# Head attention in a four-layer gated transformer kernel: score products issued for one unit and one PSUM bank at a time, in another place of TensorE's order

### What does this kernel compute?

```python
def attention(q_in, kv_in):                      # 32 x 64 x 128 each
    q, k, v = (heads(t @ W + b) for ...)         # 16 heads, width 8
    scores = einsum('bhqd,bhkd->bhqk', q, k) / sqrt(8)
    scores = where(mask, scores, -big)           # not in layer 1
    probs = softmax(scores, axis=-1)
    ctx = einsum('bhqk,bhkd->bqhd', probs, v).reshape(B, T, D)
    return ctx @ Wo + bo
...
x = x + tanh(g_xattn[l]) * xattn_l(layernorm(x), ctx_1024)
x = x + tanh(g_ffn[l]) * ffn_l(layernorm(x))     # 8 experts, top 2 or top 1, in layers 1 to 3
```

### Which lines change?

The score products are issued for one unit (one bank of each stream) at a time instead of for a round (both banks). The scores of unit 0 come ahead of the loop; those of unit 2j+1 stand at the head of round j and those of unit 2j+2 after `weigh(2j-1)` and ahead of the transposes of unit 2j; from unit 2 on each waits for one subtraction, that of the unit two before it. With one row group for each stream in a step, four products can run side by side where eight could. The warming products after the transposes of even units (three each, in rounds 0, 1 and 3) are gone. On VectorE the wait for the transposes of unit k-2 (which read the same half of `probs`) moves from ahead of the maximum to ahead of the subtraction.

```diff
-            def scores(tile, pair):
-                if tile + pair == 0:
+            def scores(k):
+                tile, pair, g = k // 4, k // 2 % 2, k % 2
+                S = (SA, SB)[g]
+                if k == 0:
                     pe.wait_ge(*c.next("k_heads"))
...
-                else:
-                    pe.wait_ge(*c.next("shifted"))
+                elif k > 1:
                     pe.wait_ge(*c.next("shifted"))
                 if mask is not None:
-                    for S in (SA, SB):
-                        pe.matmul(S[:, :].rearrange("p (m h k) -> p m h k", m=2, h=4), identb[:, :],
-                                  mask(tile).unsqueeze(2).to_broadcast([P, 2, 4, SEQ]), start=True, stop=False,
-                                  skip_group_check=True)
-                yield
-                first = 64 * pair ^ 32 * s.turned
+                    pe.matmul(S[:, :].rearrange("p (m h k) -> p m h k", m=2, h=4), identb[:, :],
+                              mask(tile).unsqueeze(2).to_broadcast([P, 2, 4, SEQ]), start=True, stop=False,
+                              skip_group_check=True)
+                yield
+                first = (64 * pair ^ 32 * s.turned) + 32 * g
+                r = slice(first, first + 32)
                 for i in range(2):
-                    for g, b2 in np.ndindex(2, 2):
-                        r = slice(first + 32 * g, first + 32 * g + 32)
+                    for b2 in range(2):
                         b = BT * tile + 2 * i + b2
-                        mm = pe.matmul((SA, SB)[g][b2 * SEQ:(b2 + 1) * SEQ, i * T:(i + 1) * T],
-                                       qT[r, b * SEQ:(b + 1) * SEQ], s.k4[r, :, b, :], start=mask is None, stop=True,
-                                       skip_group_check=True)
-                        if i == 1 and b2 == 1:
-                            mm.then_inc(*c.give("scores"))
+                        mm = pe.matmul(S[b2 * SEQ:(b2 + 1) * SEQ, i * T:(i + 1) * T], qT[r, b * SEQ:(b + 1) * SEQ],
+                                       s.k4[r, :, b, :], start=mask is None, stop=True, skip_group_check=True)
+                    if i == 1:
+                        mm.then_inc(*c.give("scores"))
                     yield
...
+            yield from scores(0)
             for j in range(ROUNDS + 1):
                 if j < ROUNDS:
-                    yield from scores(j // 2, j % 2)
+                    yield from scores(2 * j + 1)
                 else:
                     yield from idle(3)
...
                     keep_warm(s, WARM_HEADS[1])
                     weigh(2 * j - 1)
                 yield
+                if j < ROUNDS - 1:
+                    yield from scores(2 * j + 2)
+                else:
+                    yield from idle(3)
                 if j < ROUNDS:
                     transposes(2 * j)
-                    if j != 2:
-                        keep_warm(s, WARM_HEADS[2])
                 yield
...
             def maximum(k):
                 dve.wait_ge(*c.next("scores"))
+                link(c, dve.tensor_reduce(s.mx[:, k % 2, :], by_head((s.SA, s.SB)[k % 2][:, :]), AX.X, ALU.max))
+
+            def shifted(k):
                 if k >= 2:
                     dve.wait_ge(*c.next("probsT"))
-                link(c, dve.tensor_reduce(s.mx[:, k % 2, :], by_head((s.SA, s.SB)[k % 2][:, :]), AX.X, ALU.max))
-
-            def shifted(k):
                 dve.tensor_tensor(by_head(s.probs[:, k % 2, :]), by_head((s.SA, s.SB)[k % 2][:, :]),
```

### What does the profiler show before the change?

How to read it: one execution, slowest core, us unless ns; L and a number is a source line. 1 busy time by engine, 2 the same in 40 slices (tenths; PEclk the granted TensorE clock), 3 DMA queues, 4 the chain that set the end, 5 groups by cost and what they waited for, 6 DMA issues and landing times.

```text
span 1234.7 us, 25843 instructions
## 1 busy us (share of the span) xinstructions
PE 1058.6 (86%) x10082; PEld 887.1 (72%) x10082; DVE 690.3 (56%) x1560; ACT 464.4 (38%) x1005; POOL 344.3 (28%) x312
## 2 busy tenths in 40 slices
PE   5998878988789988988896988979699889889794
PEld 4666766766679986877475777857699857867783
DVE  3734744537556747583663757466566546345462
ACT  2643625436333333332351233435233245154231
POOL 1021035020250733412122521221514272331422
PEclk9998977989989999999896989889799989589797
DMA  9100001000062340000000000000123130010132
GB/s 339 53 1 1 2 1 52 2 1 2 4 200 67 91 181 13 13 1 1 1 2 5 29 20 1 1 1 2 39 76 93 45 131 8 1 36 2 36 88 74
DMA packets 54038, 52.99 MB, mean 43 GB/s; under 512 B 6816, under 2 KB 49312, under 8 KB 53024
## 3 DMA queue, kind: packets, MB, share of 16 engines
q1 hardware_dynamic: 48800, 40.85, 10.2%
q0 software_dynamic: 5120, 10.50, 2.8%
HBM read 34.02 MB, written 17.30 MB: 42 GB/s over the span
## 4 chain that ended last, share of the span: by engine, by line
PE 72%; DVE 16%; POOL 5%; issue 4%; ACT 2%; DMA 1%; SPq 1%; DVEq 0%; POOLq 0%
PE bank L1568 12%; PE bank L1580 7%; PE bank L509 5%; PE bank L498 5%; PE bank L327 5%; PE bank L290 5%; PE bank L307 4%; PE bank L485 3%; POOL small L365 3%; PE bank L836 2%; DVE probs L1020 2%; PE bank L318 2%; PE bank L908 2%; PE bank L476 2%; DVE mx L1016 2%
## 5 line engine op out<-in xcount | busy, mean ns | idle before, releaser
L365 POOL TENSOR_TENSOR small<-small,neghalf 128x4 f32<-128x4 f32 x56 | 56.6, 1019 | 475.1 <-DVE small L387 320.0
L1568 PE MATMUL bank<-xTs,qx 128*128 128x128 f32 x1160 | 160.2, 286 | 10.1 <-DVE qx L1639 6.6
L1568 PEld LDWEIGHTS bank<-xTs,qx 128*128 128x128 f32 x1160 | 143.9, 197 | 22.4 <-issue 17.0
L1254 POOL DMA_INDIRECT yg<-ybuf,posi x80 | 78.6, 983 | 182.3 <-DMA ybuf<-otx 155.8
L663 DVE TENSOR_REDUCE mx<-bank 128x8 f32<-128x512 f32 x128 | 88.1, 689 | 59.6 <-PE bank L485 57.4
L1580 PE MATMUL bank<-wmoe,otx 128*128 x764 | 106.2, 276 | 4.6 <-DVE otx L1668 3.2
L580 ACT ACTIVATE probsT<-bank 128x512 f32<-128x512 f32 x128 | 73.5, 597 | 82.5 <-PE bank L498 79.5
L498 PE MATMUL bank<-csb,probs 128*128 128x128 f32 x512 | 80.7, 289 | 22.9 <-ACT probs L584 22.9
L1580 PEld LDWEIGHTS bank<-wmoe,otx 128*128 128x128 f32 x764 | 95.0, 192 | 5.8 <-issue 5.7
L1228 POOL DMA_INDIRECT xbuf<-rows,posi x80 | 79.9, 999 | 65.6 <-DVE ebi L1215 35.3
L290 PE MATMUL bank<-warm_x,warm_w 128*128 128x224 bf16 x588 | 96.0, 272 | 0.0
(11 more groups left out here) (266 smaller groups left out, 1944.8 us busy)
## 6 DMA issues: line engine op xcount, KB each, us to landing
ybuf<-otx SPq DMA_DIRECT2D x122, 64.0 KB
xblk<-xbuf SPq DMA_DIRECT2D x26, 256.0 KB
wmoe<-in_w_moe SPq DMA_DIRECT2D x3, 2048.0 KB, 10.1
wmoe<-in_w_moe SPq DMA_DIRECT2D x1, 3072.0 KB, 11.2
xbuf<-otx SPq DMA_DIRECT2D x2, 1472.0 KB, 20.4
wmoe<-in_w_moe SPq DMA_DIRECT2D x1, 1536.0 KB, 14.5
xbuf<-rows,posi POOLq DMA_INDIRECT x80, 2.2
yg<-ybuf,posi POOLq DMA_INDIRECT x80
```

Of the source, the lines that this page charges most:

```text
L365: g.tensor_tensor(s.col(1)[:, at:at + PC], s.col(0)[:, at:at + PC], neghalf[:, 0:PC], ALU.pow)\
L1254: nc.gpsimd.indirect_dma_start(yg[:, p % 2, k, i, :], None, ybuf[g].ap(), bass.IndirectOffsetOnAxis(ap=posi[g][:, j:j + 1], axis=0)).then_ ...
L1568: mm = pe.matmul(U[half][:, ch * P:(ch + 1) * P], w[:, 0:P], xTs[:, na % 3, :], start=True, stop=True)
```

### How fast was the old version?

| what | value |
|---|---|
| time, median of 3 runs (lowest to highest) | 1241.44 us (1232.58 to 1243.58) |
| span of the profiled execution | 1234.7 us |
| TensorE busy | 1058.6 us, 86% |
| VectorE busy | 690.3 us, 56% |
| ScalarE busy | 464.4 us, 38% |
| chain that ended last: TensorE's share | 72% |
| L485, score products: instructions, busy | 1024, 36.9 us |
| L290, warming products: instructions, busy | 588, 96.0 us |
| L498, transposes: TensorE idle before them, for ScalarE's exponential | 22.9 us in 8 waits |
| L663, maximum: VectorE idle before it, for the score products | 57.4 us in 30 waits |

### Did it help?

The kernel now needs 3.1% more time.

| | before | after |
|---|---|---|
| time, median of 4 runs (lowest to highest) | 1239.58 us (1232.58 to 1243.58) | 1276.28 us (1273.74 to 1281.02) |
| ratio, 95% interval | | 1.0314 (1.0271 to 1.0357) |
| span of the profiled execution | 1234.7 us | 1273.0 us |
| mean granted clock of TensorE, share of 2.4 GHz | 0.904 | 0.876 |
| warming products, instructions and busy | 588, 96.0 us | 444, 75.3 us |

The kernel became 3.1% slower. Half of TensorE's idle time ahead of these products is gone, the warming products are fewer, and yet the span is 38.3 us longer. The profile shows one execution of each kernel; the other executions agree with it in the clock, whose mean was 0.871 to 0.877 in the four runs after the change and 0.895 to 0.909 in 26 runs of the kernel before.

The account below looks back on a forecast made before the run. TensorE was taken to set the time inside a heads stage. Scores +28, warming products -14, idle time -15 and half clock -5 gave -6 us, from a median of 1241 to about 1234 us, range 1219 to 1250.

Parts of the forecast that it names:

- the last term of the sum: Start of each heads stage: a shorter gap may spare the half clock, counted at half of 10 us, so 5 us gained.
- The gap: Start of all eight heads stages: TensorE's wait of 2.87 us was expected to become about 1 us of idle time.
- The warming products: Heads stages: nine fewer warming products for each call, 144 in all, at 0.29 us for three, 14 us saved.
- The score products: Rounds of the heads stages: four abreast instead of eight adds 0.7 to 1.05 us a round, 28 us taken over 32 rounds.
- The idle time: Start of the eight heads stages: later units' scores run while VectorE works on the first, 15 us of TensorE idle time saved.

### Why was the prediction wrong?

**What decided the outcome.** The kernel became 3.1% slower because TensorE ran at half clock (1.2 GHz) for 104 us of the eight attention stages, against 22 us before. The same steps took 1.76 to 1.87 times as long at half clock as at full, so 43 to 47% of the 82 us more, some 37 us, were lost, and the span grew by 38. Shown by one run: 116 products that nobody reads were added to the kernel after the change at the gaps ahead of the slow stretches, with the scores left as the change had made them. In the two stages without a mask they filled the gap, from 2.85 to 0.25 us; in the two of layer 2 TensorE still idled for 2.5 us and the clock fell, but they brought it back before the first scores. The half clock in the stages fell to 10 us and the time to 1242.7 us, within 0.7% of the kernel before the change.

**The step that failed** is the last term of the sum, that a shorter gap might spare the half clock, worth 5 us gained. It was some 37 us lost. Three things were wrong in it:

- The gap was taken to shrink in all eight stages (four places with this attention, two stages each; those of layer 1, the second and fourth, have no mask). In the six with a mask the wait behind the first scores fell from 2.87 to about 0.9 us or less. In the two without a mask no mask product separates the first two units, their scores run together in 1.15 us, and TensorE waits 2.85 us as before. The diff shows this: the mask product stands behind an `if`.
- In layer 2 (the fifth and sixth stage) the gap that counts is another one: TensorE waits for the value blocks ahead of the first scores, 3.04 us before the change and 3.26 after. Behind it the half clock lasted 26 us in each stage after the change. The prediction did not look there.
- The warming products were priced as time only, 14 us saved. Their removal also decides how long a lowered clock stays low. Taken out of the old order alone, they raised the half clock in the stages from 22 to 65 us and left the time where it was (ratio 1.0003). Put back into the new order, they cut it from 104 to 49 us and the span from 1273.0 to 1258.7 us, their own 14 us of work included. So both the missing products and the new order lengthen the slow stretch, the products more.

On the way in which work moves the clock, the Trainium skill, "TensorE: Matmul & The Clock Gate", section "What's actually happening", says that "the default state is throttled, and activity releases the throttle". The run with products at the gaps agrees: where they filled the gap the clock stayed up, and in layer 2, where it had fallen, it was back after 3.4 us of them. But the trace after the change also has a stretch, from 128 to 146 us, in which TensorE was busy almost without a break and the granted clock stayed at 0.50.

**The score products** were mis-sized only a little. The prediction added 28 us. The rows give 32 rounds at 2 x 1.02 instead of 1.05 us, less some 2 us for the two first rounds without a mask, so about 30. The reason it gave, four abreast instead of eight, has to be put more exactly: with both banks' scores in one stretch, but issued bank by bank, a round still took 1.15 us and the kernel 1238.2 us. Where nothing stood between the first two units after the change, they too took 1.15 us together. The cost comes with other work standing between the two units: that neither can then fill the part of the array that the other leaves free is the likely reading. The Trainium skill, "TensorE: Matmul & The Clock Gate", section "The mechanism", says that tiles in different row groups overlap. The rows agree: 1.15 us for the products of both banks against 1.02 for those of one.

**The idle time** came out as forecast: 15 us were expected to go, and TensorE's idle time in the eight stages fell from 26.1 to 11.7 us, by 14.4. That is in part luck, as it went elsewhere than thought: the six stages with a mask gained 12.7 us, the two without only 1.7. In layer 2 TensorE idled for only 0.3 us a stage because it was slow itself; at full clock, in the run with products at the gaps, it was 1.1.

**The sum with measured terms**: half clock +37, idle time -14, scores +30, warming products -14, together +39; the eight stages grew by 42.4 us, so 3 us stay unexplained, and the rest of the span shrank by 4. Without the first term the change is about a trade of equals, and the run with products at the gaps comes near that (ratio 1.0031).

What stays open: in the third and eighth stage (layers 0 and 3), which issue the same kinds of products as the fifth and sixth, the half clock lasted 3.5 us after the change and not 26. Why the same mix won the clock back soon there and late here, no run tells. Nor does one tell what in the warming products brought the clock back sooner than the rounds did.

### What carries over to other kernels?

A product that fills a wait does two jobs, and its removal must be priced for both: its time, and the clock of what follows. Look for every gap ahead of a stretch, not only the one that the change touches, and read the granted clock of each stage separately: a busy share near 100% says nothing of the speed. Where a gap can't be closed, work put into it can keep the clock: behind the first scores of the stages without a mask, 26 products filled the gap, and the next scores came 4.0 us after the first ones, as without them. Look on the timeline where such products really land: in layer 2 they stood behind another wait and put off each stage by 3.8 us. Even so, 116 products at the gaps were worth more than 144 in the rounds behind them (1.0031 against 1.0158 of the time before).

### What was not expected of the hardware?

TensorE stayed at half clock for some 20 us without a noteworthy pause in the second stage after the change, and for 26 us in each stage of layer 2. In the run with products at the gaps, behind an idle gap of 2.5 us in the same place of layer 2, 32 bf16 products of 224 columns on the whole array had the full clock back after some 3.4 us. TensorE was busy throughout in both, so in these rows its busy share does not tell how soon the clock returned. And score products of eight different array tiles overlap even when two go to each of the first four tiles before any goes to the other four: 1.15 us a round, against 1.12 us with all eight tiles in turn.
